# Expert layer of an RWKV and mixture-of-experts kernel: interleaved PSUM for the second product, gather copies on ScalarE, early norms for the next chunk

### What is the reference?

```python
def _L0_ffn_ref(x, Wc, bc, W1, b1, W2, b2):
    DM, NEXPERTS, SETS, ESIZE = (256, 32, 4, 32)
    b, s, d = x.shape
    g = Wc.shape[1]
    grouped = x.reshape(b, s // g, g, d)
    logits = jnp.einsum('bntd,des->bntes', grouped, Wc) + bc
    tie = jnp.linspace(0.0, 1e-06, g, dtype=x.dtype).reshape(-1, 1, 1)
    logits = logits + tie
    perm = (logits == jnp.max(logits, axis=-3, keepdims=True)).astype(x.dtype)
    permuted = jnp.einsum('bntd,bntes->bnesd', grouped, perm)
    inner = jax.nn.relu(jnp.einsum('bnesd,esdf->bnesf', permuted, W1) + b1)
    result_permuted = jnp.einsum('bnesf,esdf->bnesd', inner, W2) + b2
    result = jnp.einsum('bnesd,bntes->bntd', result_permuted, perm)
    return result.reshape(b, s, d)
x = x + _L0_attn_ref(_layernorm(x, axis=-1), ...)
x = x + _L0_ffn_ref(_layernorm(x, axis=-1), ...)
```

### What does the change do?

The second product takes, in one step, one half of the channels of four experts in place of both halves of two. The four experts' columns are interleaved in PSUM with a stride of four; a matmul with a slice of the identity, repeated over the columns, first writes the bias into the whole bank, and the products accumulate on it. One eviction per bank then writes four adjacent elements of `res_t` for each row, in place of four evictions of 128 columns with the bias. The order of the experts and sets in the choice is exchanged, so that four experts of a set lie side by side. All four gather copies are ScalarE's. The way back's rows `x1` live in `ring` (as `xo`) in place of `xa`, so that `xa` is free; the first four rows of the next chunk are loaded, and two of them normed, in the way back. The norm is cut in two, with the choice between its parts; VectorE's two waiting memsets in it become plain waits, and its loop over the chunks is written out.

```diff
--- before.py
+++ after.py
@@ -691,7 +691,7 @@
         wc = sb("wc", [P, CB, ES])
         bct = sb("bct", [P, 1 + G])
         b1 = sb("b1", [P, E_])
-        b2 = sb("b2", [P, CB, ES])
+        b2 = sb("b2", [P, C])
         st, mv = sb("st_e", [P, TT, 6]), sb("mv_e", [P, TT, 2])
         ve, rstd = sb("ve_e", [P, TT]), sb("rstd_e", [P, TT])
         xa = sb("xa", [P, ROWS, TT, C])
@@ -709,6 +709,7 @@
         ring = sb("ring", [P, 2, OCT * C])
         w1 = ring[:].rearrange("p b (cb es f) -> p b cb es f", cb=CB, es=OCT * S_)
         w2 = ring[:].rearrange("p b (e c) -> p b e c", e=OCT)
+        xo = ring[:].rearrange("p b (r t c) -> p (b r) t c", t=TT, c=C)
         banks = [ctx.enter_context(nc.psum_tensor(f"bank{a}", [P, 512], F32)) for a in range(8)]
 
         x1_mem = nc.dram_tensor("x1_mem", (SEQS, T, C), F32, kind="Internal").ap()
@@ -719,7 +720,7 @@
         trd, xT, lgd, lgs, gm, perm_ok = sem("trd"), sem("xT"), sem("lgd"), sem("lgs"), sem("gm"), sem("perm_ok")
         pTd, pTc = sem("pTd"), sem("pTc")
         gat = sem("gat")
-        gat_act, gat_dve = sem("gat_act"), sem("gat_dve")
+        gat_act = sem("gat_act")
         w_loaded, w1d, inn = sem("w_loaded"), sem("w1d"), sem("inn")
         w2d, res_act, res_dve = sem("w2d"), sem("res_act"), sem("res_dve")
         rtd, od, fin = sem("rtd"), sem("od"), sem("fin")
@@ -731,7 +732,12 @@
             return mem[bass.ds(n, 1)].rearrange("s (t p) c -> p (s t) c", p=P)
 
         B1 = E_ // 4
-        C1 = E_ // 2
+        RUN = 4
+        C1 = CB * E_ // RUN
+
+        def results(q, s):
+            es = E_ * s + RUN * (q // CB)
+            return res_t[:, :, q % CB, es:es + RUN]
         TD = CH * TT
 
         @block.sync
@@ -750,7 +756,7 @@
                 n = CH * c + s
                 if n:
                     sp.wait_ge(xr_loaded, 16 * n)
-                sp.dma_start(xa[:, s % ROWS], dram_rows(x1_mem, n)).then_inc(xr_loaded, 16)
+                sp.dma_start(xo[:, s % ROWS], dram_rows(x1_mem, n)).then_inc(xr_loaded, 16)
 
             def weights(mem, c, k, q):
 
@@ -762,8 +768,8 @@
                 if c == 0:
                     for s in range(ROWS):
                         fetch(c, s)
-                    weights(w1_in, c, 0, 0)
-                    weights(w1_in, c, 1, 1)
+                weights(w1_in, c, 0, 0)
+                weights(w1_in, c, 1, 1)
                 for s in range(CH):
 
                     n = CH * c + s
@@ -783,24 +789,22 @@
                         sp.wait_ge(w2d, C1 * c + (k - 1 - NOCT) * (OCT // 2))
                     weights(w1_in if k < NOCT else w2_in, c, k, k % NOCT)
                 sp.wait_ge(x1_stored, 16 * (CH * c + CH))
+                sp.wait_ge(w2d, C1 * (c + 1))
                 for s in range(ROWS):
                     fetch_x1(c, s)
                 if c + 1 < CHUNKS:
-                    sp.wait_ge(w2d, C1 * (c + 1))
-                    weights(w1_in, c + 1, 0, 0)
-                    weights(w1_in, c + 1, 1, 1)
+                    for s in range(ROWS):
+                        fetch(c + 1, s)
                 for s in range(CH):
                     n = CH * c + s
                     sp.wait_ge(fin, TT * n + TT)
                     if n:
                         sp.wait_ge(stored, 16 * n)
-                    sp.dma_start(dram_rows(out, n), xa[:, s % ROWS]).then_inc(stored, 16)
+                    sp.dma_start(dram_rows(out, n), xo[:, s % ROWS]).then_inc(stored, 16)
                     if s + ROWS < CH:
                         sp.wait_ge(stored, 16 * n + 16)
                         fetch_x1(c, s + ROWS)
-                    elif c + 1 < CHUNKS:
-                        sp.wait_ge(stored, 16 * n + 16)
-                        fetch(c + 1, s + ROWS - CH)
+                sp.wait_ge(stored, 16 * (CH * c + CH))
             sp.wait_ge(stored, 16 * SEQS)
 
         @block.gpsimd
@@ -848,7 +852,6 @@
                     pe.wait_ge(pTc, CH * c + s + 1)
                 if k:
                     pe.wait_ge(gat_act, 2 * CH * c + k)
-                    pe.wait_ge(gat_dve, 2 * CH * c + k)
                 for t in range(TT):
                     for g in range(GT):
                         last = pe.matmul(banks[4 + g][:, t::TT], xi[G * g:G * g + G, s % ROWS, t, r * P:(r + 1) * P],
@@ -872,7 +875,6 @@
                         transpose_perm(c, s + 1)
 
                 pe.wait_ge(gat_act, 2 * CH * (c + 1))
-                pe.wait_ge(gat_dve, 2 * CH * (c + 1))
                 for q in range(B1):
                     if q % (OCT // 4) == 0:
                         pe.wait_ge(w_loaded, 16 * (2 * NOCT * c + q // (OCT // 4)) + 16)
@@ -884,7 +886,7 @@
                             for s in range(S_):
                                 last = pe.matmul(banks[4 + q % 4][EF * s:EF * s + EF, j * NG:(j + 1) * NG],
                                                  w1[:, (e // OCT) % 2, cb, (e % OCT) * S_ + s, :],
-                                                 perm_x[:, cb, e * S_ + s, :], start=cb == 0, stop=cb == CB - 1,
+                                                 perm_x[:, cb, E_ * s + e, :], start=cb == 0, stop=cb == CB - 1,
                                                  tile_position=(0, EF * s))
                     last.then_inc(w1d, 1)
 
@@ -892,19 +894,23 @@
                     if q % (OCT // 2) == 0:
                         pe.wait_ge(w_loaded, 16 * (2 * NOCT * c + NOCT + q // (OCT // 2)) + 16)
                     if q < 2:
-                        pe.wait_ge(inn, E_ * c + E_ - 8 * (1 - q))
+                        pe.wait_ge(inn, E_ * c + (E_ if q else 4))
                     else:
                         pe.wait_ge(res_act, C1 * c + q - 1)
                         pe.wait_ge(res_dve, C1 * c + q - 1)
-                    for j in range(2):
-                        e = 2 * q + j
-                        pe.wait_ge(inn, E_ * c + e + 1)
-                        for cb in range(CB):
-                            for s in range(S_):
-                                last = pe.matmul(banks[4 * (q % 2) + s][:, (CB * j + cb) * NG:(CB * j + cb + 1) * NG],
-                                                 w2[EF * s:EF * s + EF, (e // OCT) % 2, e % OCT, cb * P:(cb + 1) * P],
-                                                 inner[EF * s:EF * s + EF, e, :], start=True, stop=True,
-                                                 tile_position=(EF * s, 0))
+                    cb = q % CB
+                    e = RUN * (q // CB)
+                    for s in range(S_):
+                        pick = ident[EF * s:EF * s + EF, EF * s + e:EF * s + e + RUN]
+                        pe.matmul(banks[4 * cb + s][:].rearrange("p (n j) -> p n j", j=RUN),
+                                  b2[EF * s:EF * s + EF, cb * P:(cb + 1) * P],
+                                  pick.unsqueeze(1).to_broadcast([EF, NG, RUN]), start=True, stop=False, tile_position=(EF * s, 0))
+                    for j in range(RUN):
+                        for s in range(S_):
+                            last = pe.matmul(banks[4 * cb + s][:, j::RUN],
+                                             w2[EF * s:EF * s + EF, (e // OCT) % 2, (e + j) % OCT, cb * P:(cb + 1) * P],
+                                             inner[EF * s:EF * s + EF, e + j, :], start=False, stop=j == RUN - 1,
+                                             tile_position=(EF * s, 0))
                     last.then_inc(w2d, 1)
 
                 pe.wait_ge(res_act, C1 * (c + 1))
@@ -961,7 +967,7 @@
                         channels(s + 1)
                     for r in range(2):
                         act.wait_ge(gat, 2 * (CH * c + s) + r + 1)
-                        for g in range(GT - 1):
+                        for g in range(GT):
                             n0 = TD * g + TT * s
                             last = act.activation(perm_x[:, r, :, n0:n0 + TT],
                                                   banks[4 + g][:].rearrange("p (es t) -> p es t", t=TT), ACT.Identity)
@@ -972,11 +978,7 @@
                 for q in range(C1):
                     act.wait_ge(w2d, C1 * c + q + 1)
                     for s in range(S_ // 2):
-                        for j in range(2):
-                            es = (2 * q + j) * S_ + s
-                            for cb in range(CB):
-                                last = act.activation(res_t[:, :, cb, es], banks[4 * (q % 2) + s][:, (CB * j + cb) * NG:(CB * j + cb + 1) * NG],
-                                                      ACT.Identity, bias=b2[:, cb, es:es + 1])
+                        last = act.activation(results(q, s), banks[4 * (q % CB) + s][:].rearrange("p (n j) -> p n j", j=RUN), ACT.Identity)
                     last.then_inc(res_act, 1)
 
                 for t in range(TD):
@@ -988,57 +990,55 @@
 
         @block.vector
         def _(dve):
+            def norm_stats(n):
+                slot_n = n % CH % ROWS
+                dve.wait_ge(xo_loaded, 32 * n + 32)
```

(109 more changed lines are left out.)

### Where does the old version spend its time?

The page is one execution under the profiler, slowest core; times in us unless marked ns, Lnnn a source line. Parts: engine busy times, 40 slices in busy tenths (PEclk is TensorE's granted clock), DMA queues, the critical chain, the costliest instruction groups (busy, mean ns, idle before and its releaser), DMA issues. The chain is left out here.

```text
span 3385.4 us, 45883 instructions
## 1 busy us (share of the span) xinstructions
PE 3142.1 (93%) x16128; PEld 2387.8 (71%) x16128; DVE 2903.9 (86%) x5347; ACT 1645.5 (49%) x2006; POOL 175.4 (5%) x119
## 2 busy tenths in 40 slices
PE   2899999999999999999999999999999999867768
PEld 1676777677777777777777777777777777646456
DVE  7999999998888888888888889889888888366667
ACT  1444544454555555555555555555555555335245
POOL 1101001100000000000000000000000000000000
PEclk8999999999999999999999999999999999977898
DMA  2000000001100000011000000010000000053443
GB/s 76 11 15 25 25 19 19 25 25 53 33 23 19 25 25 25 25 50 40 25 25 25 25 25 25 28 46 34 19 25 25 25 25 13 24 173 135 142 138 113
DMA packets 116107, 141.36 MB, mean 42 GB/s; under 512 B 4400, under 2 KB 111280, under 8 KB 112944
## 3 DMA queue, kind: packets, MB, share of 16 engines
q1 hardware_dynamic: 116016, 140.14, 12.6%
HBM read 89.80 MB, written 50.33 MB: 41 GB/s over the span
## 5 line engine op out<-in xcount | busy, mean ns | idle before, releaser
L283 PE MATMUL pair<-wcv_w,kf 128*128 128x256 f32 x4096 | 905.1, 379 | 3.7 <-ACT kf L382 3.7
L283 PEld LDWEIGHTS pair<-wcv_w,kf 128*128 128x128 f32 x4096 | 773.2, 190 | 133.4 <-issue 34.1
L275 PE MATMUL pair<-xk_hi,wck_w_hi 128*128 128x512 f32 x1024 | 411.5, 402 | 5.3 <-DVE xk_lo L598 5.3
L275 PE MATMUL pair<-xk_hi,wck_w_lo 128*128 128x512 f32 x1024 | 399.5, 390 | 0.0
L275 PE MATMUL pair<-xk_lo,wck_w_hi 128*128 128x512 f32 x1024 | 399.4, 390 | 0.0
L283 PE MATMUL pair<-wo_w,rw 128*128 128x256 f32 x1024 | 261.5, 414 | 63.6 <-DVE rw L641 63.6
L371 ACT ACTIVATE h<-pair,par 128x512 f32<-128x512 f32 x256 | 185.2, 774 | 264.9 <-PE pair L293 259.4
L415 ACT ACTIVATE th<-pair 128x1024 f32<-128x1024 f32 x64 | 65.5, 1024 | 501.0 <-PE pair L266 501.0
L398 ACT ACTIVATE v_sb<-pair 128x1024 f32<-128x1024 f32 x64 | 65.5, 1023 | 474.2 <-PE pair L266 474.2
L283 PEld LDWEIGHTS pair<-wo_w,rw 128*128 128x128 f32 x1024 | 213.2, 210 | 105.5 <-issue 70.0
L382 ACT ACTIVATE kf<-kf 128x1024 f32<-128x1024 f32 x256 | 271.1, 1059 | 8.1
(11 more groups left out here) (104 smaller groups left out, 4921.4 us busy)
## 6 DMA issues: line engine op xcount, KB each, us to landing
x_mem<-x SPq DMA_DIRECT2D x64, 512.0 KB, 2.9
x<-x_mem SPq DMA_DIRECT2D x48, 512.0 KB, 3.9
xa<-x_mem SPq DMA_DIRECT2D x32, 512.0 KB, 3.9
ring<-w_in SPq DMA_DIRECT2D x16, 1024.0 KB, 4.8
x<-x_in SPq DMA_DIRECT2D x16, 512.0 KB, 3.9
inner<-x_in SPq DMA_DIRECT2D x16, 512.0 KB, 5.4
x_mem<-xa SPq DMA_DIRECT2D x16, 512.0 KB, 6.3
out<-xa SPq DMA_DIRECT2D x16, 512.0 KB, 3.0
```

Of the source, the lines that this page charges most:

```text
L275: last = pe.matmul(pair[:, j, :], w[a][:, cb, m * P:(m + 1) * P], inp[b][:, cb, :], start=cb == 0 and a + b == 0, stop=cb == CB - 1 and (a ...
L283: last = pe.matmul(pair[:, t // 2, (t % 2) * C:(t % 2 + 1) * C], inp[:, b, t * P:(t + 1) * P], w[:, b, :], start=b == 0, stop=b == nb - 1)
```

### How fast was the old version?

| | before |
|---|---|
| median of three runs | 3389.13 us (3386.26 to 3391.37) |
| the profiled execution's own time | 3387.58 us |
| span of the profile | 3385.4 us |
| TensorE busy | 3142.1 us (93%) |
| VectorE busy | 2903.9 us (86%) |
| ScalarE busy | 1645.5 us (49%) |
| mean granted TensorE clock | 0.964 of full |

### What was predicted before the run?

Only the expert part changes: TensorE was to bound the second product, ScalarE's fourth copy and the norm-to-choice chain the gather. Terms -4 -16 -3 -10 +18 = -15 us gave 3374 us, range 3352 to 3391.

### Faster or slower?

Faster: a run takes 1.1% less time than it did.

The changed kernel takes 3348.38 us (median of four, 3346.58 to 3348.61), beside 3387.88 us for the kernel before (median of four): a ratio of 0.9887, 95% interval 0.9874 to 0.9899, so 38 us faster by the ratio (1.1%); the medians differ by 39.5 us. The forecast was 3374 us, with 3352 to 3391 as its range.

What follows compares the result with a forecast made beforehand.

Steps and rivals of the forecast that it cites:

- Second product: Expert part's second product: TensorE with the bias sets a step of 2.0 to 2.3 us; 4 us off for both chunks.
- Clock: Second product at TensorE's lower clock: 4.2 us a step with bias, adding 60 us, about 3430 us; chance of slower 0.14.
- Gather: Gather steps of 9.1 us: VectorE's two copies leave, about 8.4 us allowed; 10 us off over 16 steps.
- Turn between the chunks: Last add to first gather, 28.6 us: two norms and their loads leave this path; 16 us off.
- Start of the expert part: First chunk, before its first gather: the second norm moves ahead of the choice; 3 us off.
- Way back: Both chunks' way back: x1 load stalls 2.5 us each, row 4 late 10 us, VectorE's norms 3 us; 18 us lost.
- First product: First product of both chunks in the expert part: no change, 0 us.

### Why the forecast had the right direction and less than half of the size

The forecast said 15 us faster; 38 us were measured, outside its range. The main cause of the gain is the second product: its part of the change, put alone into the kernel before, took 25 us off (3361.3 us), the largest share of the whole. It is also the main cause of the miss: of the 25.6 us by which the two traces differ beyond the forecast's 15, 15.5 lie there.

**Second product: the failing step.** The forecast took a burst of 32 product records, which lasts 1.17 us in the kernel before, added a bias of as many columns at the same price, and got a step of 2.0 to 2.3 us against 2.28 before: 4 us off in both chunks. Measured were 1.78 us a step and 19.5 us off. The length of a burst that stands alone was used as the price of a burst in a stream. In the changed kernel the products start 0.89 us ahead of the bias and the bias 0.88 us ahead of the next products, though each burst still lasts 1.1 us; the last part of each runs under the next one. 32 steps of 0.50 us less are 16 us; the other 3.5 us are the tail between the last matmul and the way back, 3.3 us before and 1.5 us after in each chunk, which the forecast put at nothing. With the bias matmuls left out of the changed kernel the step fell to 1.4 us and the time to 3335.6 us, so it is TensorE that sets the 1.78 us, and no longer the evictions, which wait 0.47 us and more in each step.

The price stood in the trace of the kernel before, where the first two steps of the stage run without a wait between them, at the full clock:

```profile
3076.50 2.07 PE L904 MATMUL bank<-inner,ring 32*128 32x128 f32 x64 [1.15 <-DVE inner L1046]
```

64 records lasted 2.07 us, and 32 by themselves 1.17 us, so that the second 32 cost 0.90 us. By the Trainium skill, "TensorE: Matmul & The Clock Gate", section "Wait — 56ns, not 53.3ns?", matmuls in a stream start 55.6 ns apart for 128 columns and 215.7 ns for 512 at the full clock. The trace agrees, if a record of this float32 product counts as two such slots: each of the four row groups gets 8 product records in 0.89 us, 111 ns each, and 2 bias records in 0.88 us, 440 ns each. What the two slots are, no run here shows.

**Clock: not foreseen as a gain.** The forecast feared the lower clock for the new second product and gave it 60 us at worst (by its own terms that is 3438 us, not its 3430). The opposite came: before, TensorE waited there in every step but the first two (1.12 of 2.29 us at the full clock), and its granted clock fell from 1.00 (2.4 GHz) to 0.50 (1.2 GHz) after 10 us, 0.67 on the mean; without gaps it is 1.00, and the way back behind it, whose code is the same, begins at 1.00 in place of 0.50. That gave 2.1 us in each of two ways back, measured with the second product's part alone in the kernel before. In the Trainium skill, "TensorE: Matmul & The Clock Gate", section "What's actually happening", the clock gate follows how busy the engine has been; the trace agrees, with 0.67 in the stage of waits and 1.00 in the stage without.

**Gather: right cause, size near.** The forecast gave 10 us for VectorE's copies leaving its chain, a step (from one choice to the next) of 9.1 us falling to 8.4; 7.84 us and 13.4 us were measured. With one copy of four given back to VectorE the kernel took 3366.7 us, 18 us more, and the step 8.44 us at the full clock and up to 11.2 us below it. Before, a step took 9.0 us at a granted clock of 1.00 as at 0.81. So the norm cut in two and its dropped memsets, kept in that run, gain 0.6 us a step at the full clock and lose it at the lower one; it is the move of the copies that made the gain last, with the clock at 1.00 in the last six steps of each chunk of the changed kernel.

**Turn between the chunks: right number by luck, mostly other causes.** This is the path from the last add of chunk one to the first gather of chunk two, 28.7 us before. The forecast gave 16 us to the two norms and loads that leave it; 14.4 us were measured. But with those loads and norms put back to the chunk's start the turn was still 10.8 us shorter than before (17.8 us). VectorE's loop written out, alone in the kernel before, took it from 28.7 to 22.3 us: 5.9 us of it had been an idle time after the loop's end. The next 4.5 us, to 17.8 us, were not tried by themselves, but the traces place them: from the end of the chunk's first choice to the first gather 7.7 us pass in the kernel before, also with its loop alone written out, and 2.8 us in the changed kernel without the early norms. In the kernel before the second norm stands in between, 5.8 us of VectorE's time; in the changed one it runs ahead of the choice, beside TensorE's logits. The early norms gave 3.6 us, and one reason that they gave no more is in the trace: with them TensorE, whose loop is kept, is idle for 3.65 us at the turn with nothing shown that it waited for. Whether that is its own loop's jump was not tried.

**Start of the expert part: same cause, size too small.** The forecast gave 3 us to the second norm's move ahead of the choice in the first chunk. The first gather came 6.9 us sooner, 1.3 us of it ahead of the expert part, so that 5.6 us are the expert part's.

**Way back: right cause, somewhat less.** The forecast lost 18 us in both: 2.5 us for the first x1 load of either chunk, 10 us for the load of x1 for the fifth sequence (row 4) behind the next chunk's loads, 3 us for VectorE's norms. The first load cost nothing that the trace shows; row 4's wait was 10.0 us; the rest of the 15.6 us by which the first way back is longer than the second, 5.6 us, is what the norms and the restart behind the wait leave: 2.5 us of it at the second norm, and behind the wait the granted clock was 0.50 for some 5 us. Without the early loads and norms the first way back took 51.75 us, like the second. So this part of the change loses: without it the kernel took 3337.2 us, 11 us less than with it.

**First product.** The forecast had no change here; it is 2.2 us longer over both chunks. The same 512 records of a chunk keep TensorE busy for 16.8 and 17.0 us, against 16.0 and 15.9 before, at a mean granted clock of 0.89 and 0.88 against 0.93. So most of it is the lower clock at its start; why that lasts longer there stays open.

### What carries over to other kernels?

Price an instruction that joins a stream by the distance from start to start in a stream, and not by the length of a burst that ends in a wait: here 0.89 us against 1.17. Price the tail behind the last one too. Work moved ahead of a turn is to be set against what it delays there, load by load in the queue: 3.6 us were bought here for 15.6. And where an engine is idle at a loop's end with nothing shown that it waits for, try the loop written out first: here that alone took 6.4 us off the turn and 4 us off the kernel.

### What did the runs show of the hardware?

A jump back of VectorE's loop over the chunks left it idle for 5.9 us, in the kernel before; with the loop written out, the next chunk's first add followed the last add at once. Why the jump takes so long, no run shows. And the clock reaches over a stage's border: a stage full of waits, with a mean granted clock of 0.67 and a last wait of 3.3 us, was followed by one that began at 0.50 and lost 2.1 us by it, though that one had hardly a wait of its own.
